# Lead of a quantised attention layer: per-wave context scales on GpSimd, two weights rounded later, and a new order before the first step

**Profiler page.** How to read it: one execution, slowest core, us unless ns; L and a number is a source line. 1 busy time by engine, 2 the same in 40 slices (tenths; PEclk the granted TensorE clock), 3 DMA queues, 4 the chain that set the end, 5 groups by cost and what they waited for, 6 DMA issues and landing times.

```text
span 227.0 us, 4994 instructions
## 1 busy us (share of the span) xinstructions
PE 208.8 (92%) x1811; PEld 159.5 (70%) x1811; DVE 138.1 (61%) x459; ACT 111.5 (49%) x259; POOL 49.4 (22%) x83
## 2 busy tenths in 40 slices
PE   0797999999999989999999999989999988999895
PEld 0673677566677667786866995655666766999894
DVE  4887767489888787578455234747726364455311
ACT  3788366474454642475633664434454537004262
POOL 1613000034311421116650005631301021040000
PEclk9999999999999999999999999999999999999999
DMA  6999601180000341003759521100000000020011
GB/s 181 319 355 439 284 0 9 8 245 0 3 1 3 21 26 12 0 1 83 232 157 285 164 70 38 53 17 3 1 3 0 3 0 3 8 85 3 13 35 49
DMA packets 28367, 18.24 MB, mean 80 GB/s; under 512 B 14142, under 2 KB 25518, under 8 KB 28087
## 3 DMA queue, kind: packets, MB, share of 16 engines
q1 hardware_dynamic: 27831, 16.87, 25.9%
q0 software_dynamic: 512, 1.05, 1.5%
HBM read 14.24 MB, written 3.28 MB: 77 GB/s over the span
## 4 chain that ended last, share of the span: by engine, by line
PE 76%; DVE 11%; DMA 4%; ACT 3%; issue 2%; POOL 2%; ACTq 0%; DVEq 0%; POOLq 0%
PE ps_s L321 18%; PE ps_a L321 15%; PE ps_o L446 10%; PE ps_t L314 9%; PE ps_t L321 6%; PE ps_o L547 5%; PE ps_o L321 5%; PE ps_t L762 3%; PE ps_o L582 2%; DMA mw<-in_ctx 2%; DVE mx L1327 1%; PE ps_s L327 1%; POOL rstd L879 1%; DMA slots_in<-lin,slot_u 1%; DVE st L1248 1%
## 5 line engine op out<-in xcount | busy, mean ns | idle before, releaser
L1055 ACT ACTIVATE p<-ps_s 103x768 f32<-103x768 f32 x32 | 26.0, 811 | 32.9 <-PE ps_s L321 32.9
L1327 DVE TENSOR_REDUCE mx<-ps_a 128x8 f32<-128x616 f32 x30 | 23.9, 797 | 17.5 <-PE ps_a L321 17.3
L446 PE MATMUL ps_o<-p,vm 103*36 103x128 f32 x384 | 27.1, 277 | 0.0
L446 PEld LDWEIGHTS ps_o<-p,vm 103*36 103x36 f32 x384 | 18.8, 112 | 8.7 <-issue 7.8
L878 POOL TENSOR_SCALAR nin<-mv 128x2 f32<-128x2 f32 (+2 forms) x16 | 3.5, 221 | 86.8 <-DVE mv L1251 57.8
L547 PEld LDWEIGHTS ps_o<-moe,p 128*128 128x128 f32 x160 | 19.0, 192 | 2.9 <-issue 2.4
L1227 ACT ACTIVATE q<-ps_o,mb 128x128 f32<-128x128 f32 x32 | 9.1, 368 | 21.5 <-PE ps_o L321 14.9
L547 PE MATMUL ps_o<-moe,p 128*128 128x128 f32 x160 | 19.5, 276 | 0.0
L968 ACT ACTIVATE linT<-ps_t 128x128 f32<-128x128 f32 (+2 forms) x27 | 9.9, 372 | 15.6 <-PE ps_t L314 15.6
L879 POOL TENSOR_TENSOR rstd<-nin,neghalf 128x2 f32<-128x2 f32 (+3 forms) x20 | 16.7, 836 | 1.7
L321 PE MATMUL ps_s<-q,kblk 64*103 64x128 f32 x192 | 14.4, 282 | 0.5 <-ACT p L1055 0.5
(11 more groups left out here) (220 smaller groups left out, 418.4 us busy)
## 6 DMA issues: line engine op xcount, KB each, us to landing
tw<-in_tw SPq DMA_DIRECT2D x2, 2048.0 KB, 12.1
mw<-in_moe SPq DMA_DIRECT2D x13, 256.0 KB, 3.1
moe<-in_moe SPq DMA_DIRECT2D x2, 1024.0 KB, 9.1
slots_in<-mw SPq DMA_DIRECT2D x1, 832.0 KB, 4.6
x<-in_x SPq DMA_DIRECT2D x1, 512.0 KB, 5.4
base<-in_base SPq DMA_DIRECT2D x2, 256.0 KB, 5.2
slots_out<-mw SPq DMA_DIRECT2D x1, 512.0 KB, 6.2
slots_out<-p SPq DMA_DIRECT2D x8, 64.0 KB, 2.4
```

Source lines behind the costliest of these rows:

```text
L446: ins = pe.matmul(o[64 * r:64 * r + VW, a * TOK:(a + 1) * TOK], vm[layer][:, b, c, a, r, :], p32[0:CH, n % PRING, r, c * TOK:(c + 1) * TOK ...
L1055: act.activation(p32[0:CH, n % PRING, :, :], bank(key)[0:CH, :, 0:NC * TOK], ACT.Exp).then_inc(bank_free(key), 1)
L1327: dve.tensor_reduce(mx[:, b % 3, a, :].rearrange("t (r c) -> t r c", r=SIDES)[:, :, 32:32 + HG], bank(key)[:, :, 0:KEYS].rearrange("t r (h ...
```

**Old kernel.**

- time, median of 3 (lowest, highest): 228.4 us (228.16, 228.55)
- profiled execution: its time, its span: 228.78 us, 227.0 us
- TensorE busy in the span: 208.8 us, 92%
- VectorE, ScalarE, GpSimd busy: 138.1, 111.5, 49.4 us
- TensorE in the window 20 to 25 us: 3.56 of 5.00 us busy
- TensorE in the window 25 to 40 us: 15.00 of 15.00 us busy
- granted TensorE clock, 0 to 40 us: 1.00

**Computes.**

```python
def _act_quant(x):
    scale = 127.0 / jnp.maximum(jnp.max(jnp.abs(x), axis=-1, keepdims=True), 1e-05)
    return jnp.clip(jnp.round(x * scale), -128.0, 127.0) / scale
def _weight_quant(w):
    scale = 1.0 / jnp.maximum(jnp.mean(jnp.abs(w)), 1e-05)
    return jnp.clip(jnp.round(w * scale), -1.0, 1.0) / scale
def bit_linear(x, w):
    return jnp.einsum('bni,oi->bno', _act_quant(_rms_norm(x)), _weight_quant(w))
q = bit_linear(layernorm(x), wq); k = bit_linear(y, wk); v = bit_linear(y, wv)
scores = jnp.einsum('bhgnd,bhsd->bhgns', q / HEAD_DIM ** 0.5, k)
out = jnp.einsum('bhgns,bhsd->bhgnd', jax.nn.softmax(scores, axis=-1), v)
out = bit_linear(layernorm(out) * gamma + beta, wo)
x = x + jnp.tanh(g_xattn[0]) * out
...
```

**Modification.**

- ScalarE's squares of the context are signalled by wave. GpSimd makes the context's scales itself (power -0.5, maxima, power -1, products), wave 0 before the query's inverse root and wave 1 behind it. VectorE's `quant_scales("ctx0")` is gone.
- ScalarE rounds the weights of queries and keys first; those of values and output only after `queries(0, 0)`.
- Each rounded tile is signalled, and VectorE dequantises it as it comes. In `quant_scales` the rounding scale is made before the inverse.
- On TensorE, layer 1's keys of wave 1 come after the turn of the context of layer 0, and seven unused products are gone.
- On VectorE, `scale_weights("qk")` comes before the dequantisation of the queries, the first two maxima come before the values' weights, and the second half of the statistics of wave 1 comes after `maxima(0, 2)`.
- The weights' loading buffer moves, so that layer 1's keys don't overwrite it.

```diff
@@ TensorE
-            for i in range(WAVES):
-                keys1(i, "as"[i])
-            idle_products(4, rings["o"][1][:, 0:128])
+            keys1(0, "a")
             turn_context(0, 0)
-            idle_products(3, rings["o"][1][:, 0:128])
+            keys1(1, "s")
             turn_queries(0, 0)
@@ GpSimd
+            def context_scales(w):
+                i = norm_no["ctx0"]
+                s = slice(w * WB, (w + 1) * WB)
+                pool.wait_ge(sem("squares"), 1 + w)
+                scale, eps = NORM_FORM["ctx0"]
+                link(pool.tensor_scalar(nin[0:NK, i, s], sq[0:NK, i, s], scale, eps, ALU.mult, ALU.add))
+                ins = pool.tensor_tensor(rstd[0:NK, i, s], nin[0:NK, i, s], neghalf[0:NK, 0:WB], ALU.pow)
+                link(ins)
+                pool.wait_ge(sem("amax_context"), 1)
+                link(pool.tensor_tensor(am_y[0:NK, s], amax[0:NK, i, s], rstd[0:NK, i, s], ALU.mult))
+                link(pool.tensor_scalar(am_y[0:NK, s], am_y[0:NK, s], 1e-5, None, ALU.max))
+                link(pool.tensor_tensor(inv_y[0:NK, s], am_y[0:NK, s], minus[0:NK, 0:WB], ALU.pow))
+                link(pool.tensor_scalar(inv_y[0:NK, s], inv_y[0:NK, s], 127.0, None, ALU.mult))
+                pool.tensor_tensor(comb[0:NK, i, s], inv_y[0:NK, s], rstd[0:NK, i, s], ALU.mult).then_inc(
+                    sem("context_scales"), 1)
+                pool.tensor_scalar(inv[0:NK, i, s], am_y[0:NK, s], 1.0 / 127.0, None, ALU.mult).then_inc(
+                    sem("context_inverse"), 1)
...
-            inverse_root("ctx0")
+            context_scales(0)
             inverse_root(("q0", 0))
+            context_scales(1)
@@ ScalarE
             act.wait_ge(sem("loaded_y"), 16)
-            squares(lambda k: y[:, k, :], lambda k: yq[:, k, :], "ctx0", B, NK)
+            for i in range(WAVES):
+                squares(lambda k: y[:, k, :], lambda k: yq[:, k, :], "ctx0", batches(i), NK)
...
-            for n, (a, b) in enumerate(w0part.values()):
-                ins = act.activation(w0q[:, a:b], w0[:, a:b], ACT.Identity, scale=winv[:, n:n + 1], bias=magic[:, 0:1])
-            ins.then_inc(sem("w0_rounded"), 1)
+            def round_weights(parts):
+                for name in parts:
+                    n, (a, b) = list(w0part).index(name), w0part[name]
+                    ins = act.activation(w0q[:, a:b], w0[:, a:b], ACT.Identity, scale=winv[:, n:n + 1],
+                                         bias=magic[:, 0:1])
+                ins.then_inc(sem("w0_rounded"), 1)
...
+            round_weights("qk")
             round_context(0)
             round_queries(0)
...
             queries(0, 0)
+            round_weights("vo")
@@ VectorE
                 link(dve.reciprocal(am2[0:p, 0:n], am1[0:p, 0:n]))
-                link(dve.tensor_scalar(inv[0:p, i, 0:n], am1[0:p, 0:n], 1.0 / 127.0, None, ALU.mult))
                 scales[0] += 1
                 dve.scalar_tensor_tensor(out=comb[0:p, i, 0:n], in0=am2[0:p, 0:n], scalar=127.0,
                                          in1=rstd[0:p, i, 0:n], op0=ALU.mult, op1=ALU.mult).then_inc(
                                              sem("quant_scales"), 1)
+                link(dve.tensor_scalar(inv[0:p, i, 0:n], am1[0:p, 0:n], 1.0 / 127.0, None, ALU.mult))
...
-                dve.wait_ge(sem("rounded"), rounds)
-                for k in tiles:
+                for n, k in enumerate(tiles):
+                    dve.wait_ge(sem("rounded"), WB * (rounds - 1) + n + 1)
                     ins = dve.tensor_scalar(tile(k), tile(k), -MAGIC, inv[0:p, i, k:k + 1], ALU.add, ALU.mult)
...
             centre(0)
-            quant_scales("ctx0", NK, 8)
             centre_scales(0)
+            dve.wait_ge(sem("context_inverse"), 1)
             dequantise(lambda k: yq[:, k, :], "ctx0", batches(0), NK, "yq", 1)
             dve.wait_ge(sem("w0_rounded"), 1)
             clip_weights(Z_Q, Z_V)
+            scale_weights("qk")
...
             dequantise(lin_tile(0), ("q0", 0), range(WB), 128, "lin_q0", 2)
-            scale_weights("qk")
...
-            statistics(("q0", 1), x_tile(1))
+            i = norm_no[("q0", 1)]
+            for k in range(WB):
+                ins = dve.bn_stats(st[:, i, k, :], x_tile(1)(k))
+            link(ins)
+            maxima(0, 0)
+            maxima(0, 1)
+            dve.wait_ge(sem("w0_rounded"), 2)
             clip_weights(Z_V, Z_O)
             scale_weights("v")
-            maxima(0, 0)
-            maxima(0, 1)
             shift_queries(0, 0)
             mask_values(0)
             maxima(0, 2)
+            for k in range(WB):
+                ins = dve.bn_aggr(mv[:, i, k, :], st[:, i, k, :])
```

More of the change, by code:

```diff
@@ L73 @@
 Z_Q, Z_K, Z_V, Z_O, Z_ALL = 0, 256, 384, 448, 576
-NORMS = ["ctx0", ("q0", 0), ("q0", 1), ("mid0", 0), ("rms0", 0), ("mid0", 1), ("rms0", 1), ("moe0", 0), ("moe0", 1),
+NORMS = [("q0", 0), ("q0", 1), ("mid0", 0), ("rms0", 0), ("mid0", 1), ("rms0", 1), ("moe0", 0), ("moe0", 1),
          ("mid0", 2), ("rms0", 2), ("moe", 1),
-         ("q1", 0), ("q1h", 0), ("q1h", 1), *(("ffn1", m) for m in range(len(GROUPS)))]
+         ("q1", 0), ("q1h", 0), ("q1h", 1), *(("ffn1", m) for m in range(len(GROUPS))), "ctx0"]
 NORM_FORM = {"ctx0": (1.0 / D, 1e-6), "q0": (1.0 + 1e-6, 1e-11), "mid0": (1.0, 1e-5), "rms0": (1.0 / D, 1e-6),
@@ L171, in build @@
         neghalf = sb("neghalf", [128, 8])
+        minus = sb("minus", [128, WB])
+        am_y = sb("am_y", [NK, B])
+        inv_y = sb("inv_y", [NK, B])
         rows = sb("rows", [128, ROWS])
@@ L205, in build @@
         kraw = early_room(128, WAVES * HALVES * KEYS)
-        w0 = kraw[:, 0:Z_ALL]
         kraw = kraw.rearrange("p (n s) -> p n s", n=WAVES * HALVES)
@@ L211, in build @@
         zero = tile_w[6][:, 0:128]
+        w0 = early[:, room[0] - 2 * 512:room[0] - 2 * 512 + Z_ALL]
         tile_x = y4[:, :, :].rearrange("p b s -> p (b s)")[:, 0:SLOTS].rearrange("p (j d) -> p j d", j=TILES)
@@ L858, in link @@
                 pool.wait_ge(sem("pool_chain"), count[0])
-            given = {k: n + 1 for n, k in enumerate(k for k in NORMS if k[0] not in ("c", "rms0"))}
+            given = {k: n + 1 for n, k in enumerate(k for k in NORMS if k[0] != "rms0")}
             def inverse_root(key):
@@ L866, in inverse_root @@
                 scale, eps = NORM_FORM[kind]
-                n, p = (8, NK) if kind == "ctx0" else (GROUPS[key[1]][1] if kind == "ffn1" else
-                                                        2 if kind in ("moe0", "q1h") else
+                n, p = (GROUPS[key[1]][1] if kind == "ffn1" else 2 if kind in ("moe0", "q1h") else
                         POSTS[key[1]][1] if kind in ("mid0", "rms0") else WB, 128)
-                if kind in ("ctx0", "rms0"):
-                    pool.wait_ge(sem("squares"), 1 if kind == "ctx0" else 2 + key[1])
+                if kind == "rms0":
+                    pool.wait_ge(sem("squares"), 1 + WAVES + key[1])
                     src = sq[0:p, i, 0:n]
@@ L895, in _ @@
             pool.memset(neghalf[:, :], -0.5)
+            pool.memset(minus[:, :], -1.0)
             pool.memset(euler[:, :], math.e)
@@ L1027, in queries, with squares, round_tiles @@
                          scale=HD ** -0.5 if layer else 1.0, bias=bias_q[:, a:a + 1] if layer else 0.0)
-            def squares(src, dst, key, n, p):
+            def squares(src, dst, key, tiles, p):
                 i = norm_no[key]
-                for k in range(n):
+                for k in tiles:
                     ins = act.activation(dst(k), src(k), ACT.Square, accum_out=sq[0:p, i, k:k + 1])
                 ins.then_inc(sem("squares"), 1)
-            def round_tiles(dst, src, key, tiles, p, scales):
+            def round_tiles(dst, src, key, tiles, p):
                 i = norm_no[key]
-                act.wait_ge(sem("quant_scales"), scales)
                 for k in tiles:
-                    ins = act.activation(dst(k), src(k), ACT.Identity, scale=comb[0:p, i, k:k + 1],
-                                         bias=magic[0:p, 0:1])
-                ins.then_inc(sem("rounded"), 1)
+                    act.activation(dst(k), src(k), ACT.Identity, scale=comb[0:p, i, k:k + 1],
+                                   bias=magic[0:p, 0:1]).then_inc(sem("rounded"), 1)
             def attention(layer, beside):
@@ L1078, in squares_post @@
                 first, n = POSTS[u]
-                squares(lambda k: mid_of(first + k), lambda k: lin_of(first + k), ("rms0", u), n, 128)
+                squares(lambda k: mid_of(first + k), lambda k: lin_of(first + k), ("rms0", u), range(n), 128)
             def turned_post0(u):
@@ L1101, in _ @@
             act.wait_ge(sem("loaded_y"), 16)
-            squares(lambda k: y[:, k, :], lambda k: yq[:, k, :], "ctx0", B, NK)
+            for i in range(WAVES):
+                squares(lambda k: y[:, k, :], lambda k: yq[:, k, :], "ctx0", batches(i), NK)
             for i in range(WAVES):
                 turned_context(1, i)
```

(23 more changed lines are left out.)

**After the run.** Run time went down by 0.63%.

| | before | after |
|---|---|---|
| time, median (lowest, highest) | 228.45 us (228.16, 228.96), 6 runs | 226.92 us (226.82, 227.64), 6 runs |
| ratio, 95% interval | | 0.9937 [0.9922, 0.9953] |
| profiled execution: its time, its span | 228.78 us, 227.0 us | 227.57 us, 225.7 us |
| product that waits for the maxima of step 2 | 24.64 us | 22.94 us |

What follows compares the result with a forecast made beforehand. TensorE was taken as the limit from about 24.6 us on, the gain being an earlier start of the product waiting at 24.64 for step 2's maxima. Sum: 228.4 - 0.4 = 228.0 us, range 227.3 to 228.7.

Steps and rivals of the forecast that it cites:

- TensorE takes this back: Lead, TensorE: layer 1's keys of wave 1 make the queries' turn, products and first scores 0.2 to 0.35 us later.
- Scales: Context scales on GpSimd: query's rounding scale at 12.5 us against 12.96; rounding and dequantising end 0.2 to 0.4 us sooner.
- First maxima: VectorE's first reduce, at 20.79 before, starts 0.5 us sooner, leaving 0.35 to 0.4 us at the shift and 24.64.
- Kept behind: Behind the lead: the gain of 0.4 us is kept because TensorE is full there.
- The way to the other side: Lead: keys of wave 1 hold the queries by 1 us if GpSimd's chain delays the context that much; then 228.9 us.

**Why the prediction was wrong.**

The forecast was 228.0 us (227.3 to 228.7), a gain of 0.4; the kernel took 226.92, a gain of 1.5. The direction was right, and most of the gain is made before the attention loop. The largest cause that the runs single out is TensorE's new order: with the old one put back and everything else kept, the kernel took 227.68 us, 0.76 more and so half of the gain. The other half is what the rest of the change gains: with both the old order on TensorE and the old order of the first maxima on VectorE put back, the kernel took 227.71 us beside 228.58 before, 0.87 us. Where that half is made is only in part known (below).

- **"TensorE takes this back": this is the step that failed.** The prediction put layer 1's keys of wave 1 between the turn of the context and that of the queries, from 14.2 us and for 1.97 us, their length in the kernel before, and so had the queries turned at 16.2 us, 0.2 to 0.35 later than before. In the profile of the changed kernel the keys ran from 13.50 to 14.75, 1.25 us, and the queries were turned at 14.81, 1.03 us sooner than before (15.84) and just after they had been dequantised. Start and length were both put 0.7 us too high. Comparing two rows of the same shape elsewhere would have shown it. At the later place the keys ran at the full rate and filled TensorE's wait for the queries. The start came sooner because TensorE was free: in the kernel before it was busy without a break from 7.45 us to 16.4, so that its own line of work and not VectorE's set the turns. Keys of wave 1 and unused products held the turn of the context at 14.86 us though it was ready at 13.87, and layer 0's keys then waited for the 1.20 us copy; the prediction saw the earlier turn and gave it no value.
- **Scales: right.** The end of the query's rounding scale was put at 12.5 us against 12.96. In the six traces with the scales on GpSimd it ends between 12.13 and 12.57. In five of them it follows GpSimd's chain, which starts with the landing of the context: VectorE's first work on the context at 4.46 us gives 12.23, at 4.84 gives 12.57. In the kernel before that work started at 4.82, so the trace that the prediction read had a late landing, for which 12.5 is right. (In the changed kernel's own profile, 12.13, the context landed at 4.23 and `x` late, at 7.75; there VectorE's chain from `x` set the time.) With TensorE kept busy by unused products in its wait for the context, the scales on GpSimd are worth 0.46 us (226.85 against 227.31).
- **The rest of the 0.87 us is open.** In the trace of the kernel with both orders put back, the query's scale was 0.67 us sooner than before but the queries were turned at 15.83 against 15.84, since TensorE came no sooner. Against the kernel before, this trace is ahead by 0.41 us at the product that waits for the maxima of step 2, by 0.16 behind a stall at 50 us, by 0.28 at 84.6 us and by 0.74 at the end. The step at 84.6 is VectorE making the rounding scale before the inverse, which shortened TensorE's wait there from 0.69 to 0.57 us. The last step of 0.47 us is at 120 us, where in the kernel before the last scatter took 2.79 us from issue to landing and in all eight other traces 2.26 or 2.27. That is one execution of the kernel before; whether its median has this wait isn't known.
- **First maxima: wrong in the new order.** The prediction gave 0.5 us to having the first maxima ahead of the aggregate and the values' weights, and 0.35 to 0.4 us to it at the product for step 2. With that order alone put back the kernel took 227.03 us, 0.11 more. In the changed kernel VectorE waits 0.88 us for the first scores; the moved work, about 0.8 us, fits into that wait. With TensorE's old order the wait is 0.45 us, and there one trace has the product 0.29 us later for it, near the forecast; the medians show nothing (227.71 against 227.68).
- **Kept behind: nearly, in the trace.** 1.70 us at 22.94 are 1.45 us at 71 us, when ScalarE copies the values of layer 1 (72.22 before, 70.77 after). The difference is a stall in the loop, shown in the last section. At 139 us they are 2.04, with the two later steps named above. In the profiled execution, which took 227.57 us, 0.7 us then went at 143.95, where VectorE waited 0.74 us for gathered slots; of the seven variants' traces one has such a wait (0.78 us), the others none.
- **The way to the other side happens, but not in the median and by another cause.** The prediction feared 1 us lost by keys of wave 1 ahead of the queries, if GpSimd's chain was late. The runs show it from a late rise of TensorE's rate: in the profiled execution of the kernel whose only difference is the old order ahead of the first maxima (228.44 us, 1.4 above its median) the keys took 2.34 us and the queries were turned at 16.08. The new order opens this door, since it can leave TensorE idle ahead of the rise where unused products stood: 0.43 us in the changed kernel's profile, without harm, 1.05 and 1.35 us in those of two variants, with it.

**What to carry to other kernels.**

Before a product's length is carried to another place, compare it with one of the same shape elsewhere in the trace: a lead can run at half rate while the granted clock is printed as 1.00. Unused products are harmless while the engine would wait and cost their length where something ready stands behind them, so fill the waits, not the path: real work that nothing needs yet is the best filling. Where TensorE had waited 1.35 us, six unused products took the median from 228.57 to 227.31 us and the highest run from 230.72 to 227.97; in the changed kernel, with a shorter wait, four of them changed nothing that the runs can tell (226.85 against 226.92). Work taken off an engine's path counts only if no wait follows it that would have covered it, and if the engine behind is free to start sooner: scales 0.67 us earlier left the queries where they were while TensorE had its own backlog.

**What the runs showed of the hardware.**

**The rise of TensorE's rate moves by microseconds between executions.** TensorE began its steady work at 7.45 to 8.04 us in all nine traces, one execution each, and did the same up to the end of the keys of wave 0, between 11.7 and 12.8 us. Judged by rows of equal shape, the rate rose at about 11 us in two of them, by 12.4 us in one and between 12.7 and 14 us in four. In six of these seven TensorE was busy without a break until the rise, and in the seventh, the changed kernel, it had idled 0.43 us. In the other two TensorE had idled 1.05 and 1.35 us for the context ahead of the rise, and the rate rose past 17 and past 20 us. The two levels are those of 1.2 and 2.4 GHz: 2.26 and 1.20 us for the same four instructions. The page "TensorE: Matmul & The Clock Gate" of the Trainium skill (Part 1: The HAM clock gate) says that the point of the rise changes from run to run; the traces agree, but its spread of half a microsecond either way is less than the 3 us seen here between those seven. That a gap ahead of the rise puts it off rests on two traces and on one pair of kernels: with the scales on VectorE, 1.26 us of the median went when the gap was filled. The moment of the rise in unprofiled runs was not seen.

**Small VectorE instructions take longer while GpSimd clears memory.** VectorE and GpSimd around 50 us, timeline, the kernel before:

```profile
50.61 2.75 POOL L917 MEMSET vm<- 103x1024 f32 x3
...
52.15 0.33 DVE L1263 TENSOR_SCALAR am<-am 128x2 f32<-128x2 f32 x1
...
52.71 0.68 DVE L1265 TENSOR_SCALAR inv<-am 128x2 f32<-128x2 f32 x1
```

and the changed kernel:

```profile
48.90 2.74 POOL L937 MEMSET vm<- 103x1024 f32 x3
...
50.44 1.22 DVE L1290 TENSOR_SCALAR am<-am 128x2 f32<-128x2 f32 x1
...
51.70 0.17 DVE L1291 RECIPROCAL am<-am 128x2 f32<-128x2 f32 x1
```

A tensor_scalar of two columns takes 0.15 to 0.17 us elsewhere. In the changed kernel the instruction ends at 51.66, 0.02 us behind the clearing; in the kernel before the last one ends at 53.39 and the clearing at 53.36. The excess is 1.05 us against 0.67, and in the changed kernel it lies on the chain of waits and costs about 0.25 us of the gain; the other seven traces show 1.22 or 1.23 us too. No kernel without the clearing was run, so the tie rests on the ends that coincide. The page "GPSIMD Engine Reference" of the Trainium skill (1. Specifications) says that GpSimd shares its SBUF interfaces with VectorE and contends with two kinds of its instructions, those in a 2-port performance mode and those with two SBUF inputs. The trace shows contention but doesn't bear out the second kind for a clearing: the tensor_tensor with two SBUF inputs just before, during the same clearing, kept its usual 0.15 us, and the reduce before that its 0.80. Whether the tensor_scalar ran in a 2-port mode, no trace shows.

**GpSimd's powers** took 1.03 us for four columns of wave 0 of the context (1.00 to 1.31 elsewhere in the lead) and 1.66 to 1.73 us for eight, so a chain by waves has its first result sooner than one for both.
